# The start of a gated delta rule layer reordered: key products inside the first inverse, taps among merges, one turn in another bank

### What does this kernel compute?

```python
h = _layernorm(x) * (1 + ca) + sa
qkv = silu(conv4(h @ W_qkv.T))            # 4 taps per channel
z, beta, g = h @ W_z.T, sigmoid(h @ W_b.T), -exp(A_log) * softplus(h @ W_a.T + dt_bias)
# per head and chunk of tokens
M = where(slow, (k_beta @ k.T) * decay, 0)
Ainv = inverse(eye + M)                   # triangular
attn = where(low, q @ k.T * decay, 0)
v_new = Ainv @ v_beta - Ainv @ (k_beta * exp(g)) @ state
out_i = q * exp(g) @ state + attn @ v_new
state = state * exp(g_last) + k_dec.T @ v_new
x = x + ga * (rmsnorm(out) * silu(z) @ W_out.T)
h = _layernorm(x) * (1 + cb) + sb
x = x + gb * ((sigmoid(h @ q(w1).T) * (h @ q(w2).T)) @ q(w3).T)
```

### What was edited?

The list of the prologue is reordered, and now holds all of the slots below 0. The product of tile 3's first half is still made at its old place on TensorE (`m0.3`), while the other engines come to that tile after `dexp`. The first chunk's gates, mask, key products and `nt` (two multiplications on VectorE) stand between the pieces of the first inverse; `z.0` follows them. The taps of the tenth tile (9, counted from 0) stand among the first chunk's merge steps, and the value product `y.0` stands before slot 0. The modulation's columns go to bank `o_ps` and stand after `inv.2`; the second half of the last value tile of the first group is turned in `o_ps` instead of `l0`. The conv weights have a semaphore of their own. In the last slot `F.b` stands before `C.ot`.

```diff
--- before.py
+++ after.py
@@ -56,17 +56,19 @@
 END_SLOT = ["J.expand", "C.ks", "J.gate", "F.a", "A.dk", "C.og", "F.x", "J.kq", "A.t0", "C.y", "A.dexp", "J.mask", "F.ha", "C.ot", "C.o",
             "F.b", "J.nt", "A.v0", "A.t1", "C.su", "F.hb", "A.tr0", "J.y4", "A.ntd", "A.dm", "J.z", "F.c", "A.va", "J.x4", "A.xt", "A.ln", "A.ab",
             "F.q", "C.yo", "A.vb", "J.y5", "C.yp", "F.d", "A.tr1", "A.t2", "A.qn", "J.x5", "A.silu", "A.dg", "A.vc", "C.rho", "C.fw"]
+LAST_SLOT = ["F.a", "C.og", "F.x", "F.ha", "F.b", "C.ot", "F.hb", "F.c", "F.q", "C.yo", "C.yp", "F.d", "C.fw"]
 FILL_STEPS = (
     "p0.0 logits p1.0 decay p0.1 p1.1 t0.0 t1.0 t2.0",
-    "gates t0.1 t1.1 t2.1 silu.0 silu.1 split p0.2 p1.2 tr0.0 tr1.0 taken dk tr0.1 tr1.1 p0.3",
-    "dm ln t0.2 t1.2 ab p1.3 dg t2.2",
-    "dexp ntd silu.2 p0.4 p1.4 t0.3 t1.3 t2.3 silu.3 tr0.2 tr1.2 gneg",
-    "t0.4 t1.4 t2.4 p0.5 p1.5 silu.4 tr0.3 tr1.3 modulation inv.0 inv.1 inv.2",
-    "p0.6 p1.6 tr0.4 tr1.4 t0.5 t1.5 t2.5 silu.5 inv.3 inv.4 qn inv.5",
-    "p0.7 p1.7 tr0.5 tr1.5 inv.6 inv.7",
+    "gates t0.1 t1.1 t2.1 silu.0 silu.1 split p0.2 p1.2 tr0.0 tr1.0 taken dk tr0.1 tr1.1 m0.3",
+    "dm ln t0.2 t1.2 ab dg t2.2 dexp p0.3 p1.3 ntd",
+    "silu.2 p0.4 p1.4 t0.3 t1.3 t2.3 silu.3 tr0.2 tr1.2 gneg",
+    "t0.4 t1.4 t2.4 p0.5 p1.5 silu.4 tr0.3 tr1.3 inv.0 inv.1 inv.2 modulation",
+    "p0.6 p1.6 tr0.4 tr1.4 t0.5 t1.5 t2.5 silu.5 kq.0 gate.0 mask.0 inv.3 inv.4 qn inv.5 nt.0",
+    "p0.7 p1.7 tr0.5 tr1.5 z.0 inv.6 inv.7",
     "inv.8 inv.9 inv.10",
     "xt t0.6 t1.6 t2.6 silu.6 p0.8 p1.8 tr0.6 tr1.6",
-    "t0.7 t1.7 t2.7 silu.7 p0.9 p1.9 tr0.7 tr1.7 t0.8 t1.8 t2.8 silu.8",
+    "expand.0 t0.7 t1.7 t2.7 silu.7 p0.9 p1.9 t0.8 t1.8 t2.8 tr0.7 tr1.7 y4.0 x4.0 silu.8 t0.9 t1.9 y5.0 t2.9 x5.0",
+    "silu.9 y.0 p0.10 p1.10 tr0.8 tr1.8",
 )
 FFN0 = G * NC - NC
 
@@ -74,7 +76,7 @@
 def steps(s):
 
 
-    if s < -1:
+    if s < 0:
         for step in FILL_STEPS[s + FILL].split():
             name, _, i = step.partition(".")
             yield name, (1, int(i or 0)) if name in ("inv", "dk", "dm", "ln", "ab", "dg", "dexp", "ntd", "qn", "xt") else CT + int(i or 0)
@@ -83,14 +85,14 @@
         yield "signs", 0
     c = s % NC
     n = s // NC + 2
-    for step in SLOT if s < SLOTS - FILL else END_SLOT:
+    for step in SLOT if s < SLOTS - FILL else END_SLOT if s < SLOTS else LAST_SLOT:
         kind, name = step.split(".")
         if kind == "C":
             x = s - 1 if name in ("og", "ot", "yo", "yp", "fw") else s
-            if 0 <= x < SLOTS:
+            if 0 <= x < SLOTS and (x, name) != (0, "y"):
                 yield name, x + NC
         elif kind == "J":
-            if 0 <= s + 1 < SLOTS:
+            if s + 1 < SLOTS:
                 yield name, s + 1 + NC
         elif kind == "F":
             if s >= FFN0 - 1:
@@ -238,6 +240,7 @@
         hsp = [part("v", 1, 2 * FH + i * 2 * C, 2 * C).bitcast(BF16).rearrange("p (k n) -> p k n", k=KT) for i in range(3)]
         hres = part("v", 1, 2 * FH + 6 * C, 4 * C).rearrange("p (k n) -> p k n", k=KT)
 
+        s_cw = sem("taps_loaded")
         s_c, s_mod, s_xh, s_in, s_x, s_out = sem("first_inputs_loaded"), sem("modulation_loaded"), sem("x_half_loaded"), sem("inputs_loaded"), sem("x_loaded"), sem("out_stored")
         s_w = [sem(f"weights_loaded{t}") for t in range(CT)]
         s_wz, s_wo, s_rows, rows_stored = sem("z_weights_loaded"), sem("wout_loaded"), sem("rows_loaded"), sem("rows_stored")
@@ -274,7 +277,7 @@
             return p1 if hf == 1 and a <= 2 * CT + 1 else l2
 
         def turn_bank(a, hf):
-            return l0 if hf == 1 and a < 2 * CT else tr
+            return tr if hf == 0 or a >= 2 * CT else l0 if a < 2 * CT - 1 else o_ps
 
         def bank_t(p):
             return l2 if p < 2 else kq_ps
@@ -324,7 +327,7 @@
             sp.dma_start(xres0[:, 4:8, :], x_v[:, 4:8, :]).then_inc(s_xh, 16)
             sp.dma_start(wmod_sb[:, :, 0:2 * D], wmod_v[:, :, 0:2 * D]).then_inc(s_c, 16)
             weights(CT)
-            sp.dma_start(cw[:, :, :], convT).then_inc(s_c, 16)
+            sp.dma_start(cw[:, :, :], convT).then_inc(s_cw, 16)
             for dst, src in (
                 (wba[:, :, 0:HV], wbT.rearrange("(k p) n -> p k n", p=P)),
                 (wba[:, :, HV:2 * HV], waT.rearrange("(k p) n -> p k n", p=P)),
@@ -376,7 +379,7 @@
                     sp.wait_ge(nt_stored, n * 16)
                     sp.dma_start(blk[:, :, :].rearrange("p j i -> p (j i)"),
                                  nt_dram.rearrange("a (b j) i -> (a b) (j i)", b=NB)).then_inc(blk_loaded, 16)
-                if c == 6 and 1 <= n <= G:
+                if c == (5 if n == 1 else 6) and 1 <= n <= G:
                     sp.wait_ge(inv_step, n * INV)
                     x_store(x_dram, xu, 0, x_stored[0])
                     sp.wait_ge(xtu_ready, n)
@@ -423,7 +426,7 @@
             def mod_cols(cols):
                 for t in cols:
                     for kt in range(KT):
-                        m = pe.matmul((l0 if t < 4 else gb_ps)[:, t:t + 1], wmod_sb[:, kt, t * P:(t + 1) * P], csil[:, kt:kt + 1],
+                        m = pe.matmul((l0 if t < 4 else o_ps)[:, t:t + 1], wmod_sb[:, kt, t * P:(t + 1) * P], csil[:, kt:kt + 1],
                                       start=(kt == 0), stop=(kt == KT - 1))
                 m.then_inc(s_pro["mod"], 1)
 
@@ -526,7 +529,7 @@
 
             seed(pe, (proj_ready, 2 * CT), (tr_mm, 2 * CT), (gb_mm, NC), (mask_mm, NC), (kq_mm, NC), (z_mm, NC),
                  (y4_mm, NC), (x4_mm, NC), (y5_mm, NC), (x5_mm, NC), (ks_mm, 7), (yv_mm, NC), (su_mm, 7), (o_mm, NC), (ogt_mm, NC), (yo_mm, NC))
-            pe.wait_ge(s_c, 16 * 4)
+            pe.wait_ge(s_c, 16 * 3)
             pe.wait_ge(s_pro["csil"], 1)
             mod_cols(range(0, 4))
             turn()
@@ -552,6 +555,8 @@
                             pe.wait_ge(dtmp_ready, 2 * n)
                     pe.wait_ge(tr_done, 2 * a + hf - (a < 2 * CT))
                     src = kq[:, par, t, :] if t < 2 * KG else vtmp[:, :]
+                    if a == 2 * CT - 1 and hf == 1:
+                        pe.wait_ge(s_pro["modc0"], 2)
                     for j in range(4):
                         m = pe.transpose(turn_bank(a, hf)[:, j * C:(j + 1) * C], src[:, tok(4 * hf + j)], ident)
                     m.then_inc(tr_mm, 1)
@@ -571,8 +576,6 @@
             def diagonal_gates(n):
                 par = n % 2
                 pe.wait_ge(s_rows, 48 * n)
-                if n > 1:
-                    pe.wait_ge(s_pro["modc0"], 2)
                 pe.wait_ge(z_taken, max((n - 1) * NC + 2, NC))
                 rb = rows[:, par, :].rearrange("p (h b i) -> p h b i", h=VG, b=NB)
                 for hf, bk in enumerate((gb_ps, tr)):
@@ -590,7 +593,8 @@
                 g, c = divmod(u, NC)
                 par, ring = g % 2, u % 2
                 if name == "gate":
-                    pe.wait_ge(s_pro["modc0"], 2)
+                    if g == 1 and c == 0:
+                        pe.wait_ge(dtmp_ready, 2)
                     pe.wait_ge(s_rows, 48 * g)
                     z_wait(pe, u)
                     if c == 2 and g < G:
@@ -664,6 +669,8 @@
                         m = pe.matmul(p0[:, h * C:(h + 1) * C], xt[:, ring, h, :], r[:, h, :] if c else v[:, par, c, h, :], start=True, stop=True)
                     m.then_inc(yv_mm, 1)
                 elif name == "o":
+                    if g == 1 and c == 0:
+                        pe.wait_ge(tr_done, 4 * CT)
                     pe.wait_ge(og_ready, u)
                     pe.wait_ge(qe_ready, u + 1)
                     pe.wait_ge(at_ready, u + 1)
@@ -703,8 +710,11 @@
 
             for s in slots():
                 for name, i in steps(s):
-                    if name in ("p0", "p1", "tr0", "tr1"):
-                        tile_step(name, i)
+                    if name == "m0":
+                        tile_step("p0", i)
+                    elif name in ("p0", "p1", "tr0", "tr1"):
+                        if (name, i) != ("p0", CT + 3):
+                            tile_step(name, i)
                     elif name == "dk":
                         diagonal_keys(i[0])
                     elif name == "dg":
@@ -778,7 +788,7 @@
             def modulation():
                 act.wait_ge(s_pro["mod"], 3)
                 act.activation(gab[:, :, :], p0[:, :].rearrange("p (a n) -> p a n", a=2), ACT.Copy).then_inc(s_pro["gate"], 1)
-                act.activation(modc[:, 6:10], gb_ps[:, 6:10], ACT.Copy).then_inc(s_pro["modc0"], 1)
+                act.activation(modc[:, 6:10], o_ps[:, 6:10], ACT.Copy).then_inc(s_pro["modc0"], 1)
 
             def gate_factors():
                 act.wait_ge(s_pro["gcs_sb"], 2)
@@ -787,10 +797,11 @@
 
             seed(act, (proj_taken, 2 * CT), (silu_done, CT), (tr_done, 2 * CT), (e_ready, NC), (ad_ready, NC), (z_taken, NC),
                  (x4_ready, NC), (x5_ready, NC), (y_ready, NC), (osq_ready, NC), (ogt_ready, NC))
```

(8 more changed lines are left out.)

### Where does the old version spend its time?

How to read it: one execution, slowest core, us unless ns; L and a number is a source line. 1 busy time by engine, 2 the same in 40 slices (tenths; PEclk the granted TensorE clock), 3 DMA queues, 4 the chain that set the end, 5 groups by cost and what they waited for, 6 DMA issues and landing times. The chain is left out here.

```text
span 1260.5 us, 27477 instructions
## 1 busy us (share of the span) xinstructions
PE 1168.2 (93%) x9678; PEld 815.5 (65%) x9742; DVE 975.0 (77%) x2599; ACT 916.7 (73%) x2374; POOL 371.3 (29%) x283
## 2 busy tenths in 40 slices
PE   5866999999999999999999999999999998999998
PEld 4434676666666666666666666666766666666767
DVE  4886789867995799768995799678985799688653
ACT  3857878887788877887788877888787876634321
POOL 0003223332333323333233332323332333333300
PEclk9988999999999999999999999999999999999999
DMA  5204100231004200311004200501013102410000
GB/s 152 58 26 89 22 26 10 67 53 44 6 9 94 60 10 6 86 35 43 9 14 87 58 10 10 94 25 40 10 42 62 35 1 70 85 51 2 9 10 18
DMA packets 131112, 51.60 MB, mean 41 GB/s; under 512 B 103296, under 2 KB 123584, under 8 KB 130976
## 3 DMA queue, kind: packets, MB, share of 16 engines
q1 hardware_dynamic: 130976, 49.83, 17.4%
HBM read 35.99 MB, written 13.83 MB: 40 GB/s over the span
## 5 line engine op out<-in xcount | busy, mean ns | idle before, releaser
L975 POOL TENSOR_TENSOR rho<-msq,half 128x4 f32<-128x4 f32 x64 | 65.7, 1026 | 713.7 <-DVE msq L1206 713.7
L1107 DVE SCALAR_TENSOR_TENSOR acc<-raw,cw,acc 128x1024 f32<-128x1024 f32 x192 | 262.6, 1369 | 3.3 <-ACT acc L816 0.9
L545 PE MATMUL l<-hT,wp 128*128 128x512 f32 x472 | 228.5, 607 | 8.4 <-ACT acc L816 6.0
L545 PEld LDWEIGHTS l<-hT,wp 128*128 128x128 f32 x472 | 86.1, 194 | 71.9 <-issue 65.2
L619 PE MATMUL gb_ps<-wz,hT 128*128 128x512 f32 x256 | 127.0, 618 | 0.0
L971 POOL TENSOR_TENSOR qe<-kq,qe 128x512 f32<-128x512 f32 x64 | 109.8, 1716 | 30.9 <-ACT qe L872 30.9
L696 PE MATMUL p<-wo,ogT 128*128 128x256 f32 x464 | 117.2, 393 | 0.0
L964 POOL TENSOR_TENSOR xm<-xc,cst 128x512 f32<-128x512 f32 x64 | 82.4, 1288 | 81.4 <-DMA xc<-x_scratch 75.0
L964 POOL TENSOR_TENSOR xt<-xtc,cst 128x512 f32<-128x512 f32 x64 | 105.7, 1652 | 0.7 <-DMA xtc<-xt_scratch 0.7
L834 ACT ACTIVATE v<-tr,kabs 128x128 f32<-128x128 f32 x240 | 68.5, 370 | 50.7 <-PE tr L556 50.6
L1158 DVE TENSOR_TENSOR prod<-blk,xu 128x126 f32<-128x126 f32 (+35 forms) x488 | 100.1, 246 | 1.1
(11 more groups left out here) (234 smaller groups left out, 2513.5 us busy)
## 6 DMA issues: line engine op xcount, KB each, us to landing
wp<-wqkvT SPq DMA_DIRECT2D x64, 128.0 KB, 2.2
wz<-wzT SPq DMA_DIRECT2D x8, 512.0 KB, 4.7
nt_scratch<-xtu SPq DMA_DIRECT2D x8, 512.0 KB, 5.0
blk<-nt_scratch SPq DMA_DIRECT2D x8, 512.0 KB, 3.3
wo<-woutT SPq DMA_DIRECT2D x8, 512.0 KB, 3.6
x_scratch<-xu SPq DMA_DIRECT2D x8, 384.0 KB, 5.0
xt_scratch<-xtu SPq DMA_DIRECT2D x8, 384.0 KB, 5.4
xc<-x_scratch SPq DMA_DIRECT2D x8, 384.0 KB, 4.7
```

The costliest lines, as they stand in the source:

```text
L545: m = pe.matmul(proj_bank(a, hf)[:, :], wp[:, kt, t, :], hT[:, kt, hf * 512:hf * 512 + 512], start=(kt == 0), stop=(kt == KT - 1))
L1107: dve.scalar_tensor_tensor(out=acc[:, a % 2, :], in0=raw[:, a % 2, k:k + S], scalar=cw[:, col, k:k + 1], in1=acc[:, a % 2, :], op0=ALU.mul ...
```

### How fast was the old version?

| | before |
|---|---|
| median of 3 runs | 1260.04 us (1259.5 to 1262.63) |
| profiled execution, its own time | 1262.27 us |
| its span | 1260.5 us |
| busy: PE, DVE, ACT, POOL | 1168.2, 975.0, 916.7, 371.3 us |
| PE busy, 80 to 100 us of the span | 9.20 of 20 us, granted clock 0.67 |
| PE busy, 100 to 122 us | 15.52 of 22 us, granted clock 0.94 |
| PE busy, 158 to 175 us | 16.95 of 17 us, granted clock 1.00 |

### What was predicted before the run?

Before the slots VectorE's work and waits, then ScalarE's evacuations, table loads and turns, were taken to set the first slot; in the slots, TensorE's pace. 1260.0 - 11 - 1.3 = 1247.7, say 1248 us, range 1243 to 1254.

### What happened to the run time?

New time over old: 0.9939, so faster.

| | before | after |
|---|---|---|
| median, 18 runs each | 1262.08 us | 1254.98 us |
| ratio, 95% interval | | 0.9939 [0.9927, 0.9950] |
| profiled execution, its own time | 1262.27 us | 1255.36 us |
| its span | 1260.5 us | 1253.6 us |
| busy: PE, DVE, ACT, POOL | 1168.2, 975.0, 916.7, 371.3 us | 1172.5, 972.7, 916.8, 371.8 us |

The account below looks back on a forecast made before the run.

Parts of the forecast that it names:

- First term: Prologue, up to the first inverse's end: inverse starts near 62.5 and ends near 88 us, 4.5 us gained.
- Second term: Behind the first inverse: VectorE's 5.61 us wait goes, first slot near 111 instead of 121.95; 11 us, inverse's 4.5 included.
- The value product of the first chunk: Before the first slot: this product (1.16 us, at 125.06) only moves ahead of the slot.
- Third term: Last slot: a feed-forward product ahead of the output's turn fills TensorE's idle 2.32 us, about 1.3 us gained.
- In the slots the work follows at TensorE's pace: Regular slots: the same work follows at TensorE's pace, so bringing the first slot forward is gained at the end.
- The strongest way to a slower kernel: First inverse stalls on key products behind ScalarE's exponentials, reload no earlier: first slot some 4 us later, 1264; slower 0.03.

### Why was the prediction wrong?

The direction was right, the size was not: 1248 us with a range of 1243 to 1254 was forecast, 1254.98 was measured, 7.7 us of gain by the ratio where 12 were expected. The forecast counted from 1260.0 us, the median of three runs, and 18 runs gave 1262.08; so 2 us of the 7 by which it missed are the base, and the rest is the mechanism.

The main cause of the measured gain: the first inverse on VectorE begins 9.5 us earlier (59.01 instead of 68.48 us). Of these, 6.2 us lie behind the key norms (a reduction that the diagonal factors, and with them the inverse, hang on): VectorE no longer waits 5.06 us for the modulation ahead of the inverse, and the exponential no longer waits for an evacuation, ScalarE's copy of a product out of its bank. With the modulation alone put back the time went from a ratio of 0.9939 to 0.9982, 5.4 us of the 7.7. With the exponential's order alone put back it went to 0.9950, 1.4 us, and the inverse stood 1.56 us later behind the key norms. The other 3.2 us lie ahead of the key norms. There the start no longer waits for the conv weights, but the silu of the conditioning vector stood only 1.2 us earlier (10.37 instead of 11.54). A projection half that ran at half clock in the profile before (3.59 us, 1.98 after) made another 1.6 us, and a kernel with the same start as the changed one had that spell too, so it isn't put down to the change. The semaphore of the conv weights alone, in the kernel before, brought 0.9985, 1.9 us, and its interval just includes no gain. With the key products, the taps and the value product put back behind the inverse, and only the earlier start of the inverse and the last slot's order kept, the kernel took 1253.82 us (0.9929): the whole gain is there, within the intervals.

- First term, the inverse ends 4.5 us earlier: right. Counted from the key norms it ends 4.4 us earlier. It begins 6.2 us earlier and is 1.8 us longer, as the first chunk's two multiplications on VectorE and a short wait now stand inside it; the forecast had 1.4 us for that. In the profile it ends 7.6 us earlier (84.92 instead of 92.55), because of the 3.2 us ahead of the key norms, which the forecast put at nothing. That was luck for the total: it hid a part of what the next term missed.
- Second term, another 6.5 us behind the inverse: **this is the step that failed.** Nothing was gained there; from the end of the inverse to the first slot's projection it takes 30.6 us instead of 29.4, where the forecast had 23. Its two halves were both too short: 17 us to the end of tile 9's taps, which took 19.7 (84.92 to 104.66), and 6 us from there to the first slot, which took 10.9. The forecast removed VectorE's wait of 5.61 us for the first chunk's key products and priced what is left by adding lengths of VectorE and ScalarE. It took the last two projection halves (tile 10) and the last two turns (tile 8) as work of ScalarE, ready when wanted. They are a chain: both halves go to one bank, both turns to another, and nothing stands between them that either engine could do in the meantime. From the value product to the first slot's projection it takes 11.17 us, and VectorE waits 10.89 us for the next group's key products. In the three profiles with the old order it waits 4.44 to 4.45 us there, in the four with the new order and these steps at the end 8.75 to 10.89. So the removed wait came back behind the moved steps. In the kernel before they stood among the merge steps, where TensorE and ScalarE waited anyway. With these four steps alone moved back among and right behind the merge steps of the kernel after, the time fell from a ratio of 0.9939 to 0.9880, the wait to 1.77 us and the stretch from the last inverse piece to the first slot from 30.7 to 24.4 us. That is 5.1 us less than before the change, where 6.5 were forecast.
- The same step left the clock out, though the profile before showed it (0.67 from 80 to 100 us). In the kernel after TensorE was idle from 83.5 to 90.0 us and mostly from 99.7 to 104.3 us, and the granted clock was 0.50 from 90 to 95 and from 106 to 109 us: 1.2 GHz, and 3.51 us for a projection half that takes 1.88 at 2.4 GHz. With ten useless products in those gaps, and no other change, the clock stayed at 1.00, the first slot came 3.3 us earlier, the way from the value product to the first slot fell from 11.17 to 8.67 us, and the ratio was 0.9893. With the old order put back behind the earlier inverse there was such a second spell as well (0.50 from 102 to 106 us), and the same steps behind the inverse took 1.9 us longer than in the kernel before; against that kernel the new order gained 0.7 us behind the inverse and lost 1.8 inside it. By the Trainium skill (TensorE: Matmul & The Clock Gate, "What's actually happening") the throttled clock is the default and activity releases it. The profiles agree: 0.50 behind the idle stretches, 1.00 where the added products filled them.
- The value product of the first chunk only moves ahead of the slot, worth nothing by itself: the first slot's mask came 7.5 us earlier where its projection came 6.4, but 0.7 of that was lost again one slot later. So right to 0.4 us.
- Third term, 1.3 us from a feed-forward product ahead of the output's turn in the last slot: right. TensorE's wait before the output's turn fell from 2.32 to 1.01 us.
- In the slots the work follows at TensorE's pace: right. The mask's product was 6.84 us earlier in slot 1 and 6.99 us in slot 54; what was gained in the prologue came through. The 1.4 us lost near 1062 us are a spell of half clock that other kernels of this study had near 950 us or, as the kernel before, not at all; so it isn't put down to the change, though one profile each can't exclude it.
- The strongest way to a slower kernel, an inverse that stalls on the key products inside it: it waited 0.35 us for them, and 1.25 us with the exponential's order put back.

The parts, measured one by one, are 5.4 us (modulation), 1.4 (exponential), 1.9 (semaphore) and 1.3 (last slot, from the profile), less 1.3 for the reorder of key products, taps and value product (0.9929 without it, 0.9939 with it): 8.7 us where 7.7 were measured. Those from the times carry uncertainties of 2 to 4 us each, so the sum agrees, and no part but the modulation is settled by times alone.

### What carries over to other kernels?

Before crediting a wait that a reorder removes, list what the moved steps leave behind: steps that share one bank and follow each other without other work are a chain of product, evacuation, product, and cost their sum, not the busier engine's share. Here four such steps behind a product took 8.7 us at full clock and 11.2 with half clock in it, from that product to the next work behind them. Set among other steps ahead of it, the same four made the way to that product 3.7 us longer and left 1.2 us behind it. The Trainium skill (PSUM — Partial Sum Buffer, "Engine vs sequencer instructions") says that the queues of ScalarE and VectorE are strict FIFO and matrix products complete in program order. The profiles agree: one operation on two columns held the inverse back by 5 us. So look first for small steps that stand ahead of a long one, and whose own result is wanted much later.

Where TensorE has gaps in a stretch that sets the end, read the granted clock there, and price the products behind the gap at the level that it shows: here 3.51 us at 0.50 against 1.88 us at 1.00.

### What did the runs show of the hardware?

Ten added products, some 9 us of TensorE's work, made the kernel 5.8 us faster (0.9893 against 0.9939). At slot 0 that was 3.3 us. Of the other 3 us of the profiles' difference, 1.8 came between about 938 and 957 us, where neither profile has a spell of lower clock, and 1.4 at 1062 us, where only the kernel without the added products has one. Nothing was changed at either place; whether that belongs to the added products or to chance wasn't tested.

Kernels with the same program up to the key norms reached them between 40.17 and 43.15 us. No change made these 3 us; in single profiles they are as large as the parts that were to be told apart. Two sources can be read from the profiles. The silu of the conditioning vector, released by the load of the modulation's weights, began between 8.45 and 10.53 us, but 1.4 to 1.9 us there were only 0.3 to 1.0 us at the key norms. And the latest one, at 43.15, has one projection half at half clock (3.65 us instead of 1.98).
